# Moving weight-splitting work between VectorE and GpSimd in the front and at the end of a vision-transformer kernel

### What is the reference?

```python
h = _L0_tok_ref(x, W_lin, b_lin, class_token, position_embeddings)
h = h + _L0_attn_ref(_layernorm(h), w_q, w_k, w_v, w_o, rel_bias_table)
h = h + _L0_ffn_ref(_layernorm(h), router_w, w_gate, w_up, w_down, sw_gate, sw_up, sw_down)
h = h + _L1_attn_ref(_layernorm(h), W_delta, b_delta, W_value, b_value)
h = h + _L1_ffn_ref(_layernorm(h), W_r, W_k, W_v, mu_r, mu_k)
```

### What does the change do?

- Patches and w_lin are split in three pieces each instead of six.
- w_v is copied by one ScalarE instruction instead of two, and its low part is made by VectorE whole, ahead of the class token; GpSimd keeps the upper halves of w_k and w_q, without the wait for the first normalised chunk.
- VectorE's half of w_k moves ahead of the evacuation of the patch sums, its half of w_q into the first layer norm, between the centring and the normalisation.
- Eight filler matmuls (`keep_clock(8)`) between the patch matmuls and the first mean are left out.
- Expert e waits for its first gate and up halves at its own start, and not ahead of the last down step of expert e-1.
- In the last expert the subtractions for `u0` and for the half of the down weights move from VectorE to GpSimd, between the fetches; one piece of the last block's weights (`last_low(1)`) is subtracted earlier.

```diff
@@ gpsimd, front
-            for p in (2, 1, 0):
+            for p in (1, 0):
                 r = slice(p * W1 + W1 // 2, (p + 1) * W1)
-                pool.wait_ge(w_hi[p], 2 if p == 2 else 1)
-                if p == 0:
-                    pool.wait_ge(s["ln_lo"], 1)
+                pool.wait_ge(w_hi[p], 1)
                 g.tensor_tensor(wl[:, r], ws[:, r], wh[:, r].bitcast(F32), ALU.subtract).then_inc(s["up_lo"], 1)
@@ gpsimd, after the last expert's weights
-                for t in range(TT):
+                for t in range(3):
                     fetch(t)
+                half_low("u0", NX)
+                fetch(3)
+                down_low(NX, KH // 2)
+                fetch(4)
@@ scalar, front
-                for k in (2 * i, 2 * i + 1):
-                    for o, x, n in ((wh, wlin_s, D), (patch_h, patch_s, B * NP)):
-                        a.activation(o[:, k * n:(k + 1) * n], x[:, k * n:(k + 1) * n], ACT.Copy).then_inc(s["tok_hi"], 1)
+                for o, x, n in ((wh, wlin_s, KF * D // 3), (patch_h, patch_s, PW // 3)):
+                    a.activation(o[:, i * n:(i + 1) * n], x[:, i * n:(i + 1) * n], ACT.Copy).then_inc(s["tok_hi"], 1)
             act.wait_ge(d_w[2], 16)
-            for k in range(KD):
-                r = slice(2 * W1 + k * INNER, 2 * W1 + (k + 1) * INNER)
-                a.activation(wh[:, r], ws[:, r], ACT.Copy).then_inc(w_hi[2], 1)
+            w_high(2, W1)
@@ vector, front
-            for k in range(KF):
-                for j, (o, x, h, n) in enumerate(((wl, wlin_s, wh, D), (patch_l, patch_s, patch_h, B * NP))):
-                    r = slice(k * n, (k + 1) * n)
-                    dve.wait_ge(s["tok_hi"], 2 * k + j + 1)
+            for i in range(3):
+                for j, (o, x, h, n) in enumerate(((wl, wlin_s, wh, KF * D // 3), (patch_l, patch_s, patch_h, PW // 3))):
+                    r = slice(i * n, (i + 1) * n)
+                    dve.wait_ge(s["tok_hi"], 2 * i + j + 1)
                     sub(o[:, r], x[:, r], h[:, r]).then_inc(s["tok_lo"], 1)
+            dve.wait_ge(w_hi[2], 1)
+            w_low(2, W1)
...
                           pat(small[:], 0, [1, KD], [0, B])).then_inc(s["cls_set"], 1)
-            dve.wait_ge(w_hi[2], 1)
-            w_low(2, INNER)
+            dve.wait_ge(w_hi[1], 1)
+            w_low(1, W1 // 2)
...
                 centre(L, 0)
                 centre(L, 1)
+                if L == 0:
+                    dve.wait_ge(w_hi[0], 1)
+                    w_low(0, W1 // 2)
...
             norm(0)
-            for p in (1, 0):
-                dve.wait_ge(w_hi[p], 1)
-                w_low(p, W1 // 2)
@@ vector, last expert
-                    if final:
-                        piece_low("u0", NX)
                     low(3)
...
                         last_low(0)
+                        last_low(1)
...
                         weigh(2)
-                        dve.wait_ge(hi_e["dn"], NX + 1)
-                        sub(piece(wl, "dn", KH // 2), piece(ws, "dn", KH // 2),
-                            piece(wh, "dn", KH // 2)).then_inc(lo_e["dn"], 1)
                         return
...
-                last_low(1)
                 last_low(2)
@@ tensor
-                pe.wait_ge(s["tok_lo"], 2 * k + 2)
+                pe.wait_ge(s["tok_lo"], 2 * (k // 2) + 2)
...
-            keep_clock(8)
             pe.wait_ge(s["cls_set"], 1)
             norm(0)
...
-                    if e == 1:
-                        half_ready(0, 1)
-                        pe.wait_ge(s["g_xl"], 1)
+                    half_ready(0, e)
+                    pe.wait_ge(s["g_xh"], e)
+                    pe.wait_ge(s["g_xl"], e)
                     gate_up(0)
...
-                    half_ready(0, e + 1)
                     down(3).then_inc(s["g_y"], 1)
 
                 for e in range(1, NX):
                     gathered_expert(e)
+                half_ready(0, NX)
```

More of the change, by code:

```diff
@@ L321, in _ @@
             sp.wait_ge(w_lo[2], 1)
-            sp.wait_ge(s["up_lo"], 1)
             sp.dma_start(part(2).rearrange("p (k n) -> p k n", k=HP), rows(w_o, HP)).then_inc(d_w[2], 16)
@@ L351, in _ @@
             sp.wait_ge(w_lo[0], 1)
-            sp.wait_ge(s["up_lo"], 3)
+            sp.wait_ge(s["up_lo"], 2)
             load("g0", 0)
             sp.wait_ge(w_lo[1], 1)
-            sp.wait_ge(s["up_lo"], 2)
+            sp.wait_ge(s["up_lo"], 1)
             load("u0", 0)
@@ L433, in _ @@
                     r = slice(2 * W1 + (t - 4) * W1 // 4, 2 * W1 + (t - 3) * W1 // 4)
-                    pool.wait_ge(w_hi[2], 3)
+                    pool.wait_ge(w_hi[2], 2)
                     w = g.tensor_tensor(wl[:, r], ws[:, r], wh[:, r].bitcast(F32), ALU.subtract)
@@ L1511, in _ @@
             pe.wait_ge(w_lo[2], 1)
-            pe.wait_ge(s["up_lo"], 1)
             def value(pair, n):
@@ L1546, in _ @@
             pe.wait_ge(w_lo[1], 1)
-            pe.wait_ge(s["up_lo"], 3)
+            pe.wait_ge(s["up_lo"], 2)
             for c in range(C):
```

### Where does the old version spend its time?

One profiled execution on the slowest core, in us unless ns is written; L12 is line 12 of the kernel. 1 busy time (PEld: TensorE's weight loads), 2 busy tenths in 40 slices (PEclk: granted clock), 3 DMA queues, 4 the chain that ended last, 5 costly groups with the idle time before them and its releaser, 6 DMA issues.

```text
span 353.7 us, 7837 instructions
## 1 busy us (share of the span) xinstructions
PE 330.7 (94%) x3338; PEld 310.0 (88%) x3338; DVE 215.6 (61%) x380; ACT 197.7 (56%) x334; POOL 141.8 (40%) x98
## 2 busy tenths in 40 slices
PE   8989999999999999989999989999999998985994
PEld 8967787899998999879999979999999998974794
DVE  2738133556554778376738593948485876548485
ACT  4772333765656693355877555656555554644681
POOL 3132002485443142538574555646464871000031
PEclk9998999999999999999999999999999999999898
DMA  7945450003001422493747456565648230000002
GB/s 286 398 124 160 139 199 0 6 4 120 4 4 24 157 89 73 158 326 123 236 148 237 150 182 204 164 210 151 216 155 299 87 95 19 5 5 0 1 2 70
DMA packets 30501, 44.46 MB, mean 126 GB/s; under 512 B 1586, under 2 KB 19314, under 8 KB 30332
## 3 DMA queue, kind: packets, MB, share of 16 engines
q1 hardware_dynamic: 27868, 39.89, 34.0%
q0 software_dynamic: 960, 2.43, 2.1%
q10 hardware_dynamic: 1632, 1.57, 1.4%
HBM read 38.22 MB, written 5.49 MB: 124 GB/s over the span
## 4 chain that ended last, share of the span: by engine, by line
PE 61%; DVE 14%; ACT 8%; issue 5%; DMA 5%; POOL 4%; SPq 1%; another core or an unknown queue 1%; ACTq 0%; DVEq 0%; POOLq 0%
PE ps L1457 16%; PE ps L1459 15%; PE ps L1458 15%; DVE c_region L909 4%; DMA w_stage<-in_w_q 4%; PE ps L1590 2%; PE ps L1617 2%; PE ps L1489 2%; PE ps L1482 2%; DVE w_lo L909 2%; DVE s_region L1247 2%; POOL v_region L467 2%; PE ps L1575 1%; ACT w_hi L635 1%; POOL w_lo L410 1%
## 5 line engine op out<-in xcount | busy, mean ns | idle before, releaser
L1457 PE MATMUL ps<-c_region,w_hi 128*128 128x256 f32 (+2 forms) x320 | 95.0, 297 | 1.9 <-DVE s_region L1247 1.0
L1458 PE MATMUL ps<-c_region,w_hi 128*128 128x256 f32 (+2 forms) x320 | 92.0, 287 | 0.0
L1459 PE MATMUL ps<-c_region,w_lo 128*128 128x256 f32 (+2 forms) x320 | 91.9, 287 | 0.0
L1457 PEld LDWEIGHTS ps<-c_region,w_hi 128*128 128x128 f32 x320 | 61.0, 191 | 3.5 <-DVE c_region L909 1.6
L405 POOL TENSOR_TENSOR w_lo<-w_stage,w_hi 128x1024 fp32r<-128x1024 f32 x15 | 44.5, 2968 | 47.9 <-ACT w_hi L635 47.9
L1458 PEld LDWEIGHTS ps<-c_region,w_hi 128*128 128x128 f32 x320 | 61.0, 191 | 0.2
L1459 PEld LDWEIGHTS ps<-c_region,w_lo 128*128 128x128 f32 x320 | 61.0, 191 | 0.0
L909 DVE TENSOR_TENSOR c_region<-s_region,c_region 128x512 fp32r<-128x512 f32 (+1 forms) x44 | 48.1, 1093 | 18.3 <-ACT c_region L770 12.6
L635 ACT ACTIVATE w_hi<-w_stage 128x1024 fp32r<-128x1024 f32 (+1 forms) x42 | 49.6, 1192 | 4.3 <-DVE v_region L1302 4.3
L1457 PE MATMUL ps<-xn_hi,w_hi 128*128 128x296 f32 x152 | 47.7, 314 | 0.7 <-DVE s_region L1137 0.7
L1458 PE MATMUL ps<-xn_lo,w_hi 128*128 128x296 f32 x152 | 45.4, 299 | 0.0
(11 more groups left out here) (184 smaller groups left out, 645.3 us busy)
## 6 DMA issues: line engine op xcount, KB each, us to landing
w_stage<-in_w_gate SPq DMA_DIRECT2D x17, 512.0 KB, 3.8
w_stage<-in_w_up SPq DMA_DIRECT2D x17, 512.0 KB, 4.6
w_stage<-in_w_down SPq DMA_DIRECT2D x8, 1024.0 KB
expert_rows<-zeros SPq DMA_DIRECT2D x1, 1792.0 KB, 13.8
v_region<-in_patches SPq DMA_DIRECT2D x3, 576.0 KB, 6.2
v_region<-expert_rows SPq DMA_DIRECT2D x1, 1536.0 KB, 7.1
expert_out<-v_region ACTq DMA_DIRECT2D x6, 256.0 KB, 5.0
v_region<-in_w_l SPq DMA_DIRECT2D x1, 1280.0 KB, 6.9
```

The source lines that it names most:

```text
L1457: mm(o, a_h, b_h, start=start, stop=False)
L1458: mm(o, a_h, b_l, start=False, stop=False)
L1459: return mm(o, a_l, b_h, start=False, stop=stop)
```

### How long did it take before?

| | before |
|---|---|
| time, median of 3 runs | 355.91 us (354.61 to 356.23) |
| profiled execution, time and span | 355.91 us, 353.7 us |
| TensorE (PE) busy | 330.7 us, 94% |
| VectorE (DVE) busy | 215.6 us, 61% |
| ScalarE (ACT) busy | 197.7 us, 56% |
| GpSimd (POOL) busy | 141.8 us, 40% |
| mean granted TensorE clock | 0.987 |

### What was predicted before the run?

The prediction took TensorE, busy 94% of the span, to carry the kernel. Its sum was 355.9 + 2.0 (front) + 1.4 (collision) + 0.5 (clock) + 0.4 (end) = 360.2 us, range 357.3 to 362.8.

### Faster or slower?

New time over old: 1.0052, so slower.

The changed kernel takes 357.49 us (median of 20 runs, 354.96 to 359.82) where the kernel before takes 355.56 us (20 runs, 354.45 to 357.89). The ratio is 1.0052 with a 95% interval of 1.0030 to 1.0074: slower by 1.9 us, interval 1.1 to 2.6 us.

What follows compares the result with a forecast made beforehand.

Steps and rivals of the forecast that it cites:

- The delay of the front: Patches to first value matmul: VectorE's early w_v and w_k subtractions delay the evacuations; values begin about 2.0 us later.
- The collision with GpSimd: Front: GpSimd's half of w_k starts just ahead of VectorE's, likely costing another 2.3 us, chance 0.6; 1.4 us summed.
- The clock: Front: without the filler matmuls TensorE idles about 3 us and its clock may drop earlier, about 0.5 us.
- The end: Last expert: the last fetch follows GpSimd's down subtraction and ends near 301 us; 0 to 1 us, 0.4 summed.

### Why was the prediction wrong?

The forecast was 360.2 us (357.3 to 362.8), 4.3 us above the kernel before. Slower was right, and 357.49 lies just inside the range, but the measured loss of 1.9 us (1.1 to 2.6) is less than half of it.

**The main cause.** VectorE subtracts its half of w_k ahead of the evacuation of the patch sums. Its queue runs in order, so the evacuations wait for ScalarE's copy of w_k and then for the subtraction. With VectorE's new order alone (its halves of w_k and w_q early) put into the old kernel, VectorE stood idle for 2.18 us until w_k's copy was done and subtracted for 1.23 us; the evacuations started at 19.5 instead of 16.3 us and the first value matmul at 28.45 instead of 26.7 to 27.7, and the kernel lost 1.0 ± 0.5 us at equal clock. Over all runs the order costs 1.1 ± 0.3 us. With both subtractions put back behind the norm and the rest of the change kept, 0.4 ± 0.5 us was left: there the coarse pieces and all of w_v ahead of the class token still move the evacuations to 18.4 us and the first mean to 19.45, but the values start at 27.29, as the copy of w_q hides most of this. The half of w_q was not what held the front: in the old kernel with the new order it was done near 24.8 us, and the normalisation waited until 25.84 for the inverse deviation. No run moved the half of w_q alone. With the half of w_k put behind the evacuations but still ahead of the centring, the first mean came 1.2 us earlier, the centring started at 21.69 us as before (21.77), and the time stayed 1.2 us up: the half has to leave the whole chain and not only its first step.

**The delay of the front (+2.0 us in the sum): right mechanism, too large.** I forecast the first mean at 20.9 us and the values 2.0 us later than 26.72; measured were 20.50 and 28.35, 1.6 us later. The term was too large on average (the runs give 1.1 ± 0.3 us for VectorE's order), and in part because the profile of before was a lucky one: in the old front the values start 7.49 us after ScalarE begins to copy w_q, and this copy began at 19.23 us there and at 20.19 in a second trace of the same kernel. In the new front the VectorE queue is the bound, whether w_q comes early or late (28.33 us with a copy at 18.99, 28.35 with one at 20.34). Against these two traces of the old kernel the loss is 1.6 us when w_q is early and 0.7 us when it is late.

**The collision with GpSimd: the step that failed (+1.4 us in the sum).** I expected GpSimd to start its half of w_k first and to stall VectorE's half by 2.3 us. VectorE won by 0.05 us: it started at 18.27 and took its usual 1.23, and GpSimd started at 18.32 and took 3.40 instead of 2.36. No TensorE wait in the front names GpSimd's half, so nothing was lost. The order alone in the old kernel gave the same picture (VectorE 1.23 us from 18.38). The collision did come one step later, at w_q's half (2.32 us instead of 1.22), but the inverse deviation that the normalisation needs was written from 25.25 us on for 0.45 us, so the normalisation could not have started before about 25.7 anyway. The Trainium skill, "SBUF — State Buffer", in the section on the two separate sides, says that of a VectorE operation with two SBUF inputs and a GpSimd operation that reads SBUF, whichever starts first holds the shared ports for its whole instruction. The trace agrees: the loser took 1.04 us longer where the winner needed 1.23. What was wrong was my guess at who comes first. I had VectorE ready for its half at 18.8 us, and it was ready near 18.3, as its subtraction of w_v ended at 18.0 and not at 18.4.

**The clock: failed (+0.5 us).** I expected that without the eight filler matmuls the clock would fall earlier. With them put back into the changed kernel the time was 356.74 us at a mean clock of 0.9864, without them on the same chip 356.40 us at 0.9870. In the front of the five traces with the filler TensorE spent about 17 us in all at the lower clock, and as much in the five without it. The half-clock stretch at the start of the values has the same length in both first traces: the matmuls ran about 0.43 us apart for about 3.4 us (from 26.7 us before, from 29.5 us after), then 0.23 us apart. That is the lower level (1.2 GHz) and then the upper one (2.4 GHz); ahead of the fall TensorE had waited 1.1 us for the squares before, and 2.3 and 0.7 us for the patch sums and the squares after.

**The end (+0.4 us in the sum): inside the forecast of 0 to 1 us, by another way, and that was luck.** I expected the last fetch to come late. ScalarE scaled its rows at 300.88 us, before the change at 301.20, so it cost nothing. What happened was that GpSimd's subtraction for `u0` stretched VectorE's last low part to 2.78 us and TensorE waited 0.57 us, and that GpSimd's subtraction for the down weights stretched VectorE's scaling of fetched rows from 0.48 to 2.29 us just ahead of the merge. Against that, splitting the fetches removed a gap of 3.5 us on ScalarE. From expert 6 to the merge the new end takes 30.97 to 31.02 us and the old one 30.19 to 30.64. Over the whole time the runs give 0.2 ± 0.3 us.

**What the first pair of traces would have told.** Their spans differ by 0.7 us only. That is +1.6 (front), -2.8 (a ScalarE standstill that only the trace of before has), +0.8 (end) and +1.0 (half clock after the last mean). The standstill is probably not the change's: four experiments with large parts of the change have it, and one of them is the changed kernel with a single subtraction moved. But both traces of the kernel before have it and neither of the two of the changed kernel does, and on the one chip where it was missing throughout no trace of the kernel before was taken. So this is not shown.

**Left open.** The 1.9 us on the first chip and the 1.0 to 1.2 us at equal clock on the others agree within their intervals. If the difference between them is more than noise, it may lie in the clock; the runs of the kernel before on the first chip have no record of it.

### What carries over to other kernels?

Weight work that nobody waits for yet should not stand in an in-order queue ahead of an evacuation or a normalisation that the next matmuls wait for: here one subtraction of 1.2 us, and the wait for the copy that it reads, put a floor under the first dense stage. Before moving work, ask what bounds that stage in the worst of several traces, since one trace may show a lucky load. And when two engines are released by the same event, price both outcomes of who comes first, and look whether the loser is on the path.

### What did the runs show of the hardware that was not expected?

ScalarE stood still with its inputs ready while GpSimd issued a row of indirect DMAs. In six of ten traces it did so for 3.0 to 3.8 us near 146 us, and started again 0.6 to 1.4 us after the last of the issues had ended; in the other four the gap was at most 0.94 us. All five traces on chips A and C have it, none of the three on chip B, and at equal clock chip B ran the kernel before about 2 us faster (355.9 against 357.9 and 358.1 us in the fit, at a clock of 0.985). The same ScalarE instruction of the program stood still, whether or not ScalarE had seven instructions fewer ahead of it, so its place in the queue does not decide it. The chip alone may not either: in the first pair of traces the kernel before has it and the changed kernel does not. What the cause is was not tried.

The copy of w_q, whose load is issued near 6.5 us, started between 19.0 and 20.6 us from trace to trace, mostly as the load landed, and it decides the front of the kernel before. The mean granted clock moves the time by 0.26 us per 0.001; it ranged from 0.977 to 0.993 over the runs of the kernel before, which is 4 us, twice the effect that was looked for.
